# A cross-attention and FFN kernel on eight cores: gate weights, an activation table, and FC1's first operands

### Which function is being tuned?

```python
ig = (ifg @ igate_w.T + igate_b).T          # ifg = [q, k, v], q = layernorm(x), k = v = ctx
fg = (ifg @ fgate_w.T + fgate_b).T
log_f = jax.nn.log_sigmoid(fg)
cs = jnp.cumsum(log_f, axis=1)
log_D = where(mask, cs[:, :, None] - cs[:, None, :], -inf) + ig[:, None, :]
D_mat = jnp.exp(log_D - max_log_D)
C = qk * D_mat
h = einsum(C / (normalizer + EPS), v)       # then layernorm(h) * ln_scale
x = x + h
hf = layernorm(x) * ln_gamma + ln_beta
y = silu(hf @ w1 + fc1_bias)                # w1 = (q1 - 128) * scales, by groups of 128 rows
out = x + 0.5 * (y @ w2 + fc2_bias)
```

### What does the change do?

Four things change. The gate weights come from memory once (16 columns for each of 12 groups of rows, laid out so that one partition's values stand together) and are copied four times side by side in the two operations that already prepared them. ScalarE runs one logarithm on a spare column ahead of everything else. The copy of the input gates out of PSUM moves from ahead of the exponential to behind the logarithm. For chunk 1, the high part is made by four ScalarE copies, placed between the four operations that make `hfull`, and the low part by four VectorE subtractions; FC1's part k of unit 0 waits for quarter k alone.

```diff
-        gw_raw = staged[:, 0, 0:3 * KT * 2 * GR].rearrange("p (k h) -> p k h", h=2 * GR)
+        gw_raw = staged[:, 0, 0:3 * KT * 2 * NH].rearrange("p (k h) -> p k h", h=2 * NH)
+        gb_row = staged[0:1, 0, 3 * KT * 2 * NH:(3 * KT + 1) * 2 * NH]
...
+        def four(ap):
+            return ap.rearrange("p k (g q h) -> p (k g) q h", g=2, h=NH)
+        def copies(ap, k):
+            return ap.rearrange("p k (g h) -> p (k g) h", h=NH).unsqueeze(2).broadcast_to([P, 2 * k, GR // NH, NH])
...
-            sp.dma_start(gw_raw[:, :, :], gate_wT.rearrange("(k p) h -> p k h", p=P)).then_inc(l_gate, 16)
+            sp.dma_start(gw_raw[:, :, :], gate_wT.rearrange("p (k h) -> p k h", h=2 * NH)).then_inc(l_gate, 16)
...
+            act.wait_ge(s_["c_zero"], 3)
+            act.activation(spare[:, :], neghalf[:, 0:1], ACT.Ln, scale=-1.0)
...
-                    act.activation(wg[:, 0:KT, :], gw_raw[:, 0:KT, :], ACT.Copy, scale=float(DH) ** 0.5
+                    act.activation(four(wg[:, 0:KT, :]), copies(gw_raw[:, 0:KT, :], KT), ACT.Copy, scale=float(DH) ** 0.5
...
+                    ms = slice(c % PAIR * P, (c % PAIR + 1) * P)
                     for k in range(KT):
-                        last = act.activation(hfull[:, n % 2, k, c % PAIR * P:(c % PAIR + 1) * P],
-                                              SA[:, 0, k * P:(k + 1) * P], ACT.Identity, bias=bcol[:, k:k + 1],
-                                              scale=gcol[:, k:k + 1])
-                    last.then_inc(s_["hfull_ready"], 1)
+                        last = act.activation(hfull[:, n % 2, k, ms], SA[:, 0, k * P:(k + 1) * P], ACT.Identity,
+                                              bias=bcol[:, k:k + 1], scale=gcol[:, k:k + 1])
+                        if c == 1 and k < KT - 1:
+                            last.then_inc(s_["hf_part"], 1)
+                        if c == 1 and k > 0:
+                            if k == KT - 1:
+                                last.then_inc(s_["hfull_ready"], 1)
+                            act.wait_ge(s_["hf_part"], k)
+                            act.activation(hhi[:, 0, k - 1, ms], hfull[:, 0, k - 1, ms], ACT.Copy).then_inc(s_["hh_part"], 1)
+                    if c == 1:
+                        act.wait_ge(s_["hfull_ready"], 2)
+                        act.activation(hhi[:, 0, KT - 1, ms], hfull[:, 0, KT - 1, ms], ACT.Copy).then_inc(s_["hh_part"], 1)
+                    else:
+                        last.then_inc(s_["hfull_ready"], 1)
                 c = due("hhi", t)
-                if c >= 0:
+                if c >= 0 and c != 1:
...
                     act.activation(g_e[:, :], SC[GR:2 * GR, 1, 0:R], ACT.Abs).then_inc(s_["g_one"], 1)
                     act.activation(g_r[:, :], SC[GR:2 * GR, 1, 0:R], ACT.Relu, scale=-1.0)
-                    act.activation(g_i[:, :], SC[0:GR, 1, 0:R], ACT.Copy).then_inc(s_["g_evac"], 1)
...
                     act.activation(g_e[:, :], g_e[:, :], ACT.Ln, bias=1.0).then_inc(s_["g_exp"], 1)
+                    act.activation(g_i[:, :], SC[0:GR, 1, 0:R], ACT.Copy).then_inc(s_["g_evac"], 1)
...
-                if 0 <= c < PAIR:
+                if c == 0:
                     low_part(dve, c)
+                if c == 1:
+                    for k in range(KT):
+                        dve.wait_ge(s_["hh_part"], k + 1)
+                        dve.tensor_tensor(hlo[:, 0, k, P:R], hfull[:, 0, k, P:R], hhi[:, 0, k, P:R].bitcast(F32), ALU.subtract
+                                          ).then_inc(s_["hl_part"], 1)
...
+                if u == 0:
+                    pe.wait_ge(s_["hl_part"], k + 1)
```

More of the change, by code:

```diff
@@ L152, in build @@
         wg = sb("wg", [P, 2 * KT, 2 * GR])
-        gb_row = sb("gb_row", [1, 2 * GR])
         gbt = sb("gbt", [P, 2 * GR], F32R)
@@ L160, in build @@
         negc = sb("negc", [P, 1])
+        spare = sb("spare", [P, 1])
         epsrow = sb("epsrow", [P, PAIR * GR])
@@ L202, in build @@
                  "rec_ready h_evac h_ready upd_psum state_ready h_mv h_eps h_rstd hs_ready x1_ready o_mv o_eps o_rstd "
-                 "r_coef r_a r_ready hn_ready hT_psum hfull_ready hhi_ready hlo_ready "
+                 "r_coef r_a r_ready hn_ready hT_psum hfull_ready hhi_ready hlo_ready hf_part hh_part hl_part "
                  "fc1_part part_act part_dve pre_ready y_ready yhi_ready ylo_ready fc2_part z_free").split()
@@ L289, in normalise, with rounded @@
                               ).then_inc(s_["h_ready"], 1)
+        def rounded(c):
+            return c + (c == 0)
         def low_part(eng, c):
-            eng.wait_ge(s_["hhi_ready"], c + 1)
+            eng.wait_ge(s_["hhi_ready"], rounded(c))
             hs = (slice(None), c // PAIR % 2, slice(None), slice(c % PAIR * P, (c % PAIR + 1) * P))
@@ L377, in _ @@
             pool.memset(maskneg[:, :].bitcast(F32), 0.0).then_inc(s_["c_zero"], 1)
-            pool.memset(neghalf[:, :], -0.5)
+            pool.memset(neghalf[:, :], -0.5).then_inc(s_["c_zero"], 1)
             pool.memset(negc[:, :], NEG)
@@ L390, in _ @@
             pool.memset(hint[:, :, :, :], 0.0).then_inc(s_["c_const"], 1)
-            pool.wait_ge(s_["c_zero"], 2)
+            pool.wait_ge(s_["c_zero"], 3)
             pool.affine_select(out=ident[:, :], in_=ident[:, :], compare_op=ALU.not_equal, fill=1.0, base=0,
@@ L864, in _ @@
                     dve.wait_ge(s_["c_srow"], 1)
-                    dve.tensor_copy(gbt[0:1, :], gb_row[:, :])
+                    rep = gb_row.rearrange("p (g h) -> p g h", h=NH).unsqueeze(2).broadcast_to([1, 2, GR // NH, NH])
+                    dve.tensor_copy(gbt[0:1, :].rearrange("p (g q h) -> p g q h", g=2, h=NH), rep)
                     dve.drain()
-                    dve.tensor_tensor(gbt[GR:GR + 1, :], gb_row[:, :], gbt[0:1, :].bitcast(F32), ALU.subtract
+                    dve.tensor_tensor(gbt[GR:GR + 1, :].rearrange("p (g q h) -> p g q h", g=2, h=NH), rep,
+                                      gbt[0:1, :].bitcast(F32).rearrange("p (g q h) -> p g q h", g=2, h=NH), ALU.subtract
                                       ).then_inc(s_["c_gb"], 1)
-                    dve.tensor_tensor(wg[:, KT:2 * KT, :], gw_raw[:, KT:2 * KT, :], gw_raw[:, 2 * KT:3 * KT, :], ALU.add
-                                      ).then_inc(s_["c_wg"], 1)
+                    dve.tensor_tensor(four(wg[:, KT:2 * KT, :]), copies(gw_raw[:, KT:2 * KT, :], KT),
+                                      copies(gw_raw[:, 2 * KT:3 * KT, :], KT), ALU.add).then_inc(s_["c_wg"], 1)
                 c = due("x1", t)
@@ L941, in fc1 @@
                 if jp == 0 and k == 0:
[L942 to L945, removed]
+                    if more(pe, "hhi_ready", rounded(PAIR * n + 1)):
+                        pe.wait_ge(s_["hhi_ready"], rounded(PAIR * n + 1))
+                    if more(pe, "hlo_ready", rounded(PAIR * n + 1)):
+                        pe.wait_ge(s_["hlo_ready"], rounded(PAIR * n + 1))
+                if u == 0:
+                    pe.wait_ge(s_["hl_part"], k + 1)
                 for jj in range(JU):
@@ L1152 @@
     NH = inputs['L0_xattn_igate_w'].shape[0]
-    GR = 32
-    heads = [2 * r + e for e in range(2) for r in range(NH // 2)] * (GR // NH)
+    heads = [2 * r + e for e in range(2) for r in range(NH // 2)]
     gates_w = [np.asarray(inputs[f'L0_xattn_{g}gate_w'])[heads] for g in 'if']
@@ L1162 @@
     shared = {
-        "gate_wT": np.concatenate(gates_w).T,
+        "gate_wT": np.concatenate(gates_w).T.reshape(-1, P, 2 * NH).transpose(1, 0, 2).reshape(P, -1),
         "gate_b": np.concatenate(gates_b)[None, :],
```

### What did one profiled run look like?

One profiled execution on the slowest core, in us unless ns is written; L12 is line 12 of the kernel. 1 busy time (PEld: TensorE's weight loads), 2 busy tenths in 40 slices (PEclk: granted clock), 3 DMA queues, 4 the chain that ended last, 5 costly groups with the idle time before them and its releaser, 6 DMA issues.

```text
span 299.4 us, 4759 instructions; the slowest of 8 cores (296.1 to 299.4 us)
## 1 busy us (share of the span) xinstructions
PE 267.6 (89%) x1656; PEld 217.2 (73%) x1656; DVE 213.9 (71%) x513; ACT 152.9 (51%) x271; POOL 131.3 (44%) x147
## 2 busy tenths in 40 slices
PE   2798997666999996699999997799999999999994
PEld 2566684454888874488888876688788888888883
DVE  1538589778867889853696968975987966775751
ACT  1444855937554449273257449443435575544340
POOL 5330214630898981255375541280744542313321
PEclk9999997975599999758999999799999999999999
DMA  5899995000003010000004100000010000010001
GB/s 155 215 288 285 303 327 167 12 0 1 2 0 107 0 35 0 1 2 0 2 35 143 36 2 0 0 0 2 1 72 0 2 0 0 2 71 1 2 0 70
DMA packets 16797, 17.55 MB, mean 59 GB/s; under 512 B 2420, under 2 KB 12660, under 8 KB 16774
## 3 DMA queue, kind: packets, MB, share of 16 engines
q1 hardware_dynamic: 16486, 16.95, 18.9%
q10 hardware_dynamic: 288, 0.31, 0.4%
HBM read 15.16 MB, written 2.10 MB: 58 GB/s over the span
## 4 chain that ended last, share of the span: by engine, by line
PE 68%; DVE 16%; issue 5%; ACT 4%; DVEq 3%; DMA 2%; POOL 1%; POOLq 0%
PE ZZ L973 25%; PE YY L949 19%; PE SA L1131 4%; PE SC L1054 4%; DVE ybuf L655 3%; PE SC L1082 3%; PE SC L1109 3%; DMA xr<-x 2%; DVE g_r L693 2%; PE SC L1120 2%; PE YY L927 1%; PE SA L1092 1%; PE SA L1036 1%; PE SA L1140 1%; PE SA L1095 1%
## 5 line engine op out<-in xcount | busy, mean ns | idle before, releaser
L655 DVE SCALAR_TENSOR_TENSOR ybuf<-YY,ccol,ybuf 128x256 f32<-128x256 f32 x192 | 83.5, 476 | 38.0 <-PE YY L949 26.8
L949 PE MATMUL YY<-hhi,w 128*128 128x256 f32 x256 | 73.7, 308 | 14.5 <-DVE ybuf L655 11.5
L405 POOL TENSOR_TENSOR ylo<-yfull,yhi 128x512 fp32r<-128x512 f32 x32 | 44.2, 1381 | 74.8 <-ACT yhi L507 74.7
L949 PEld LDWEIGHTS YY<-hhi,w 128*128 128x128 f32 x256 | 51.4, 201 | 26.9 <-DVE ybuf L655 17.3
L949 PE MATMUL YY<-hlo,w 128*128 128x256 f32 x256 | 69.7, 293 | 0.0
L949 PEld LDWEIGHTS YY<-hlo,w 128*128 128x128 f32 x256 | 51.7, 202 | 4.0
L973 PE MATMUL ZZ<-w2h,yhi 128*128 128x512 f32 x128 | 53.4, 417 | 0.6 <-POOL ylo L405 0.6
L973 PE MATMUL ZZ<-w2l,yhi 128*128 128x512 f32 x128 | 51.9, 406 | 0.0
L973 PE MATMUL ZZ<-w2h,ylo 128*128 128x512 f32 x128 | 51.9, 405 | 0.0
L492 ACT ACTIVATE ybuf<-YY,ccol 128x256 f32<-128x256 f32 x64 | 32.7, 565 | 35.9 <-PE YY L949 35.9
L507 ACT ACTIVATE yhi<-yfull 128x512 fp32r<-128x512 f32 x32 | 20.1, 628 | 31.3 <-DVE yfull L674 31.3
(11 more groups left out here) (144 smaller groups left out, 414.6 us busy)
## 6 DMA issues: line engine op xcount, KB each, us to landing
w_raw<-q SPq DMA_DIRECT2D x16, 512.0 KB, 11.0
kT<-ctxT SPq DMA_DIRECT2D x4, 512.0 KB, 6.9
vaug<-ctx SPq DMA_DIRECT2D x8, 256.0 KB, 3.9
out<-xr SPq DMA_DIRECT2D x8, 256.0 KB, 2.1
xr<-x SPq DMA_DIRECT2D x7, 256.0 KB, 10.2
staged<-gate_wT SPq DMA_DIRECT2D x1, 384.0 KB
xr<-x ACTq DMA_DIRECT2D x1, 256.0 KB, 6.4
ccol<-cols ACTq DMA_DIRECT2D x1, 44.0 KB, 6.8
```

Of the source, the lines that this page charges most:

```text
L405: pool.tensor_tensor(ylo[:, u % YD, :], yfull[:, u % YD, :], yhi[:, u % YD, :].bitcast(F32), ALU.subtract).then_inc(s_["ylo_ready"], 1)
L655: last = dve.scalar_tensor_tensor(out=acc, in0=ypsum[k % 2][:, js], scalar=s1c[:, k * NJ + j:k * NJ + j + 1], in1=acc, op0=ALU.mult, op1=A ...
L949: last = pe.matmul(ypsum[k % 2][:, js], w1[:, k, j * P:(j + 1) * P], ht[:, n % 2, k, :], start=ht is hhi, stop=ht is hlo)
```

### What were the times without the change?

| | |
|---|---|
| median of 3 runs | 300.45 us (300.43 to 301.94) |
| the profiled execution's own time | 301.35 us |
| span of its slowest core | 299.4 us (cores 296.1 to 299.4 us) |
| TensorE matmul busy | 267.6 us (89%) |
| VectorE busy | 213.9 us (71%) |
| ScalarE busy | 152.9 us (51%) |
| granted TensorE clock, 60 to 70 us / 70 to 80 us / 200 to 290 us | 0.77 / 0.50 / 1.00 |
| chain that ended last, by engine | PE 68%, DVE 16%, issue 5%, ACT 4%, DMA 2% |

### What did the forecast say?

The prediction took a serial chain across engines up to about 75 us, then a nearly full TensorE, as the bound. Terms +0.9 - 0.6 - 0.4 gave about -0.1 us: 300.3 us, range 298.4 to 301.9.

### Faster or slower?

The edit cost 1.2% of the run time.

The changed kernel took 305.76 us (median of six runs, 303.6 to 326.29), the kernel before on the same chips 300.8 us (300.43 to 302.13). The ratio is 1.0122, with a 95% interval of 1.0091 to 1.0152: slower by 1.2%, about 3.7 us.

The account below looks back on a forecast made before the run.

Parts of the forecast that it names:

- A start that comes later or sooner should reach the end almost one for one: Whole kernel: serial chain up to about 75 us, then TensorE nearly full, so start shifts carry through to the end.
- a lower clock: Slower side: a lower granted clock on top of the added table load would give 302 us instead of 301.4 us.
- The copy behind the logarithm gains 0.37 us: First gate step: moving the input gates' copy, about 0.37 us, behind the logarithm leaves the step net 0.9 us later.
- The logarithm first brings a second load into the first gate step's chain: First gate step: the exponential loads its table too and the logarithm's load returns behind it, 1.28 us more.
- The quarters bring 0.6 us: Chunk 1, FC1's start: some 2 us sooner, but ScalarE's idle was 1.08 us and its copies cost 0.5 us more.
- The smaller gate weights let x come 0.4 us sooner: Loading: gate weights 288 KB smaller, not in 256-byte pieces; if sharing DMA engines with x, statistics start about 0.4 us sooner.
- The sum of these terms, -0.1 us: Whole kernel: +0.9 for the gate step, -0.6 for FC1's start, -0.4 for loading, about -0.1 us, giving 300.3 us.
- the second load alone remains: Strongest slower case: x lands no sooner and ScalarE's queue eats the quarters' gain, giving 301.4 us.

### Why was the prediction wrong?

The forecast was 300.3 us, no change. The measured ratio was 1.0122.

The main cause of the slowdown is the late copy of the input gates, the one part that the forecast counted as a pure gain. It was counted for the first gate step, where it does take the 0.37 us copy off ScalarE's chain. But the same code runs in all four gate steps. In the fourth, TensorE waits for VectorE, which has the gate work and FC1's additions to do. The first addition behind the gate scans now comes 0.26 us sooner (7.10 instead of 7.36 us after the first FC1 product of that stage). TensorE then runs through its spare work at full clock, waits 1.8 us at the end of the stage, and is given half clock in the full stage that follows: 13.9 us for 85 products in place of 10.9 us. In the kernel before, the half clock fell inside the starved stage and was free.

Five measurements show it. From the starved stage's first FC1 product to the 138th product after it, all eight cores took 25.2 to 25.3 us before, and six of eight took 28.2 us or more after. With only the copy put back it took 25.2 to 25.3 us on all eight, the ratio fell from 1.0122 to 1.0033, and the median of all core spans fell from 298.4 to 295.5 us. The kernel before with the late copy alone took 28.2 to 28.3 us on all eight, was slower by 0.9%, and its median core span rose from 297.5 to 300.3 us. And 18 products of constants that keep TensorE at work in that stage brought the changed kernel to 0.9964, with a median core span of 295.2 us, and did nothing for the kernel before (1.0005).

The late copy is not the only cost. By the reported time, that of the slowest core, the early logarithm weighs more: taking it out brought the ratio to 0.9996, where putting the copy back left 1.0033. On the median core the late copy is the larger by far, and there the effects nearly add up: the late copy costs 2.9 us and the early logarithm 1.0 us, the quarters bring 2.75 us, and the sum, 1.15 us, stands beside the measured 0.9 us.

Point by point:

- "A start that comes later or sooner should reach the end almost one for one", since TensorE is nearly full after 75 us. This step failed. In the kernel before, TensorE was busy for 14.7 of the 20 us from 110 to 130 us (profiled core) and for 7.3 of the 10 us from 180 to 190 us (core 1). On core 1 a lead of 3.2 us at 175 us was down to 0.2 us at 203 us. That lead itself was no early start: it was 0.1 us at 109 us, and 3.1 us came between the third gate step and the fourth, where the half clock moved as well (granted clock from 110 us on, in steps of 10 us: 0.93, 0.67, 0.71 before and 1.00, 0.83, 1.00 after). The place of the half clock against the work decides, and the forecast had named a lower clock only as something that may happen to come on top.
- The copy behind the logarithm gains 0.37 us. This term was priced at the first gate step alone. At the fourth it costs 3.0 us, as said above.
- The logarithm first brings a second load into the first gate step's chain. This held: loads at 17.70 and 19.43 us, and the step grew from 3.07 to 4.10 us, 1.03 us where 0.9 us was forecast. Taking the early logarithm out shortened the step by 1.42 us, brought the median core 1.0 us and the slowest core, by the ratio, 3.8 us. None of 80 core spans was above 300 us without it, where with it six of 32 were. Why one or two cores per run then lose up to 5 us more than the rest is not settled; on the profiled core the half clock held longer, 10.2 us in place of 6.8 us (29.8 us for the stretch that took 28.2 us elsewhere).
- The quarters bring 0.6 us. The direction was right and the size too small: at the last part of FC1's second unit the changed kernel's median core stood at 72.3 us, without the quarters at 74.1 us, a gain of 1.8 us. The four small copies of the high part cost ScalarE less than the 0.5 us set for them: `hfull` and the copies hold it for 2.19 us (55.60 to 57.79), where `hfull` and the whole copy held it for 1.91 us (56.21 to 57.60 and 58.12 to 58.64), 0.28 us more. At the end the quarters were worth 2.75 us on the median core, but nothing clear of the noise in the time (ratio 1.0137 without them, 1.0122 with them).
- The smaller gate weights let x come 0.4 us sooner. On the profiled core it came 1.16 us sooner, but the row that the forecast took was that of the core where x came last. On the median of the eight cores the first statistics start at 5.4 us before and 5.5 us after, and the first gate activation at 17.1 us in both. This term failed: nothing came of it there.
- The sum of these terms, -0.1 us, was near what the median core showed at the last part of FC1's second unit (72.5 us before, 72.3 us after). That is luck, as the errors of its terms cancelled: by the same medians the early logarithm cost 1.6 us up to there (70.7 us without it), the quarters brought 1.8 us and the loading nothing.
- The named way to the slower side, "the second load alone remains", gave 301.4 us. The kernel before with the late copy alone reaches 303.4 us without any second load.

On the tables, the Trainium skill's page "ScalarE: Activation LUTs", section "Table sets: the hidden batching unit", counts one load for a logarithm followed by an exponential, by a set that holds both. This kernel's traces differ, and they decide: with the logarithm first, the exponential has a load of its own, 1.28 us at 17.70 us, and so has the next logarithm at 19.43 us.

What stays open: why additions that come 0.26 us sooner decide where the half clock falls. With the copy ahead of the exponential and no filling, TensorE waits 1.84 us in the middle of the starved stage, and on 15 of 16 cores the half clock begins 0.3 to 0.9 us behind that wait. With the copy behind the logarithm and no filling that wait is 1.55 us and the clock stays full; on 29 of 32 cores the half clock begins 0.5 to 1.7 us behind the wait of 1.83 us at the stage's end. But the other four cores had these same waits in the middle of the stage and kept the full clock through both stages, so the waits alone do not decide it.

Only in part shown is where the 0.26 us come from. ScalarE's logarithm ends 0.38 us sooner after the stage's first FC1 product (2.79 in place of 3.17 us), but the first gate scan on VectorE starts only 0.06 us sooner (3.14 in place of 3.20 us). The rest arises while GpSimd computes the low part of FC1's activated result: before, VectorE's second scan takes 1.87 us beside it; after, that scan is through in 0.74 us and the shorter instruction behind it takes 1.31 us in place of 0.38 us. That GpSimd draws these instructions out was not tested. The late copy with the clock kept up and nothing else changed, the quarters alone and the early logarithm alone were not run.

### What carries over to other kernels?

A step that runs once per tile pair has to be priced at each place where it runs: here a copy moved for the first gate step changed the fourth, 160 us later. Where TensorE goes from a starved stage into a full one, read the granted clock of both stages before and after: the mean over the span (0.937 before, 0.932 after on the profiled core) hides that the half clock moved from work that waited onto work that did not. Where an earlier start is lost again, a few products of constants in the starved stage are a cheap test of whether the clock took it. And where the time is that of the slowest core, look at the median core too: the quarters were worth 2.75 us there and nothing clear of the noise in the time.

### What did the runs show of the hardware?

Moving one ScalarE instruction of 0.37 us changed TensorE's clock from 0.88 and 1.00 to 1.00 and 0.75 in the two stages behind it, and cost 3.0 us there, eight times its own length, on all eight cores when it was moved alone. The starved stage itself kept its 14.3 to 14.4 us in every kernel, half clock or not: TensorE's last wait in it ends with VectorE's additions. Filled with 18 products (13.77 us of 14.4 us busy in place of 9.61 us of 14.3 us), TensorE kept the full clock on all eight cores. The Trainium skill's page "TensorE: Matmul & The Clock Gate", Part 1, names an idle state of 1.2 GHz and a busy one of 2.4 GHz and says that recent activity sets which one is granted; the traces agree, with the same product at 0.63 us or 0.40 us and both fillings at 1.00.
